# Two spare rows' sets for the empty tiles, a rope turn moved next to the keys' turns, and the last pair's output weights split between its two scalings

## What was changed

1. There are three blocks of spare rows instead of one. An empty tile at place 0 has column `PADCOL`, one at place 1 has `PADCOL + 1`, and their entries point to different rows. `t_new` is no longer set for empty tiles.
2. In the loop TensorE turns the rope queries of batch 1, half 0 ahead of the rope product of half 1, and VectorE does its parts in the same order; the two units change places in `BODY_NAMES`.
3. In the last pair ScalarE and VectorE split the output weights of place 0 before the inner rows are split, VectorE between its two scalings.
4. In the last group VectorE's split of expert 1's weights comes after the normalisation of the last probabilities. The second tile's first turn comes between the two products of the first pair. The spare rows are written after the rope turns of the prologue.

```diff
-ROWS = T + P
+SPARE = 3 * P
+ROWS = T + SPARE
...
-    t[:, C_PAD] = T + p
+    t[:, C_PAD:C_PAD + 3] = T + p[:, None] + np.array([0, P, 2 * P])
+    t[:, C_EMPTY] = PADCOL + p % 2
...
-    qr01 pv11 pt13 pv12 qr10 qt01 pv13 kvc qr11 qt10 xt0 krt qt11 qa0 qa1 qa2 xt1 qa3 lg qa4 qa5 rk
+    qr01 pv11 pt13 pv12 qr10 qt01 pv13 kvc qt10 qr11 xt0 krt qt11 qa0 qa1 qa2 xt1 qa3 lg qa4 qa5 rk
...  TensorE, group()
                     keys(u, r)
+                    rotary_turn(u, r, g + 1, 1, 0)
                     rotary(u, r, 1, 1)
-                    rotary_turn(u, r, g + 1, 1, 0)
...  TensorE, up(i, wait_weights, between=None)
                     ins.then_inc(h_full[s], 1)
+                    if s == 0 and between:
+                        between()
...
-                up(i, wait_weights)
+                up(i, wait_weights, (lambda: turn_tokens(1, 1, 0)) if first else None)
...
             idle_products(5, 2)
-            turn_tokens(1, 1, 0)
...  ScalarE, pair(..., last=False)
+                if last:
+                    wo_of_tile(0, i, first)
                 for s in range(2):
                     inner_turned(s, i)
-                for s in range(2):
+                for s in range(last, 2):
                     wo_of_tile(s, i, first)
...  VectorE, group()
-                if not more:
-                    split(1)
                 quarters(hs, u, r, "pt12")
                 if more:
                     latents_low(hs, u, r)
                 normalise(g, 1, 3)
+                if not more:
+                    split(1)
...
                     keys_low(hs, u, r, g + 1)
+                    rotary_low(hs, u, r, 1, 0)
                     rotary(u, r, g + 1, 1, 1)
-                    rotary_low(hs, u, r, 1, 0)
...
-            chain(dve.tensor_tensor(t_new[:, :], t_new[:, :], t_end[:, :], ALU.max))
...
-            dve.tensor_scalar(t_map[:, 2:3], t_map[:, 2:3], float(PADCOL), None, ALU.min).then_inc(map_made, 1)
+            dve.tensor_scalar(t_map[:, 2:3], t_map[:, 2:3], cst[:, C_EMPTY:C_EMPTY + 1], None, ALU.min).then_inc(map_made, 1)
...  VectorE, pair(..., last=False)
-                if not first:
+                if last:
+                    scaled(i, 1 - k, (0,))
+                    wo_of_tile(0, i)
+                    scaled(i, 1 - k, (1,))
+                elif not first:
                     scaled(i, 1 - k)
                 for s in range(2):
                     inner_turned(s, i)
-                for s in range(2):
+                for s in range(last, 2):
                     wo_of_tile(s, i)
...  GpSimd
-            spare_rows()
             for s in range(GB):
                 for half in range(2):
                     rotary(U_PRO, 0, 0, s, half)
+
+            spare_rows()
...
-            pool.tensor_copy(listed[:, PADCOL, :], prefill[:, 0, :]).then_inc(spare_ready, 1)
+            pool.memset(listed[:, PADCOL:PADCOL + 2, 1], 0).then_inc(spare_ready, 1)
+            pool.tensor_copy(listed[:, PADCOL:PADCOL + 2, 0], cst[:, C_PAD + 1:C_PAD + 3]).then_inc(spare_ready, 1)
```

More of the change, by code:

```diff
@@ L59 @@
 PADCOL = E * SLOTS
-C_ID, C_COS, C_SIN, C_KPOS, C_TOK, C_IOTA8, C_PAD, C_TILE, C_LANDED, C_END = (int(n) for n in np.cumsum(
-    [0, P, R, R, L + LOOKBACK, 4, 8, 1, 1, 1]))
+C_ID, C_COS, C_SIN, C_KPOS, C_TOK, C_IOTA8, C_PAD, C_TILE, C_LANDED, C_EMPTY, C_END = (int(n) for n in np.cumsum(
+    [0, P, R, R, L + LOOKBACK, 4, 8, 3, 1, 1, 1]))
 assert AHEAD <= P
@@ L317, in xattn_moe_program @@
         sb = maker(top)
-        listed = sb("listed", [P, PADCOL + 1, 2], I32)
+        listed = sb("listed", [P, PADCOL + 2, 2], I32)
         cnt_i = sb("cnt_i", [P, E], I32)
@@ L977, in turn_tokens, with up @@
                 ins.then_inc(xt_full[s], 1)
-            def up(i, wait_weights):
+            def up(i, wait_weights, between=None):
                 ex = [tile_expert(pe, i * 2 + s) for s in range(2)]
@@ L1254, in wo_of_tile, with pair @@
                 act.activation(wo_hi[s][:, :], wos[:, bass.ds(ex * WO, WO)], ACT.Copy).then_inc(wo_hi_done[s], 1)
-            def pair(i, wait_weights, first=False):
+            def pair(i, wait_weights, first=False, last=False):
                 if wait_weights:
@@ L1276, in _ @@
             pair(E - EARLY, True)
-            with act.Fori(E - EARLY + 1, PAIRS) as i:
+            with act.Fori(E - EARLY + 1, PAIRS - 1) as i:
                 pair(i, False)
+            pair(PAIRS - 1, False, last=True)
         @block.vector
@@ L1776, in wo_of_tile, with scaled, pair @@
                                   ALU.subtract).then_inc(wo_split[s], 1)
-            def scaled(n, k):
-                cols = [dve.value_load(col_of[0:1, bass.ds(n * 2 + (s - 2), 1)], min_val=0, max_val=PADCOL)
-                        for s in range(2)]
-                for s in range(2):
+            def scaled(n, k, places=(0, 1)):
+                cols = [dve.value_load(col_of[0:1, bass.ds(n * 2 + (s - 2), 1)], min_val=0, max_val=PADCOL + 1)
+                        for s in places]
+                for s, col in zip(places, cols):
                     dve.wait_ge(y_full[s], n)
                     wait(dve, y_added[s], n * 16 - 16)
-                    dve.tensor_scalar(ysb[s][k][:, :], Y_BANK[s][:, :], listed[:, bass.ds(cols[s], 1), 1].bitcast(F32),
+                    dve.tensor_scalar(ysb[s][k][:, :], Y_BANK[s][:, :], listed[:, bass.ds(col, 1), 1].bitcast(F32),
                                       None, ALU.mult).then_inc(y_done[s], 1)
-            def pair(i, k, first=False):
+            def pair(i, k, first=False, last=False):
                 for s in range(2):
@@ L1807, in _ @@
                 pair(i, i % 2, first=(i == 0))
-            with dve.Fori((E - EARLY + 1) // 2, PAIRS // 2) as m:
+            with dve.Fori((E - EARLY + 1) // 2, PAIRS // 2 - 1) as m:
                 for k in range(2):
                     pair(m * 2 + k, k)
+            pair(PAIRS - 2, 0)
+            pair(PAIRS - 1, 1, last=True)
             scaled(PAIRS, 1)
@@ L1825, in spare_rows @@
                 pool.wait_ge(spare_ready, 1)
+                half = SPARE // 4
                 for s in range(2):
-                    rows = slice(64 * s, 64 * s + 64)
-                    pool.dma_start(out[T + 64 * s:T + 64 * s + 64, :], zrow[rows, :]).then_inc(y_added[s], 16)
-                pool.dma_start(xn2_rows[T:ROWS, :], zrow[:, :]).then_inc(spare_st, 16)
+                    first = T + 2 * half * s
+                    pool.dma_start(out[first:first + 2 * half, :].rearrange("(p k) d -> p k d", k=2),
+                                   zrow[0:half, :].unsqueeze(1).to_broadcast([half, 2, D])).then_inc(y_added[s], 16)
+                pool.dma_start(xn2_rows[T:ROWS, :].rearrange("(p k) d -> p k d", k=3),
+                               zrow[:, :].unsqueeze(1).to_broadcast([P, 3, D])).then_inc(spare_st, 16)
             def spare_entries():
@@ L1899, in _ @@
             group(U_LAST, 0, G - 1, False)
-            pool.tensor_copy(listed[:, PADCOL, :], prefill[:, 0, :]).then_inc(spare_ready, 1)
+            pool.memset(listed[:, PADCOL:PADCOL + 2, 1], 0).then_inc(spare_ready, 1)
+            pool.tensor_copy(listed[:, PADCOL:PADCOL + 2, 0], cst[:, C_PAD + 1:C_PAD + 3]).then_inc(spare_ready, 1)
             pool.wait_ge(list_in, 16)
-            pool.wait_ge(spare_ready, 4)
+            pool.wait_ge(spare_ready, 5)
             pool.wait_ge(map_ready, 1)
@@ L1914, in pick @@
                 wait(pool, xt_full[s], turned)
-                col = pool.value_load(col_of[0:1, bass.ds(t, 1)], min_val=0, max_val=PADCOL)
+                col = pool.value_load(col_of[0:1, bass.ds(t, 1)], min_val=0, max_val=PADCOL + 1)
                 pool.tensor_copy(idg[s][k][:, :], listed[:, bass.ds(col, 1), 0]).then_inc(idg_ready, 1)
@@ L1940, in rows_of @@
                     wait(pool, y_added[s], n * 16 - 16)
-                    col = pool.value_load(col_of[0:1, bass.ds(n * 2 + (s - 2), 1)], min_val=0, max_val=PADCOL)
+                    col = pool.value_load(col_of[0:1, bass.ds(n * 2 + (s - 2), 1)], min_val=0, max_val=PADCOL + 1)
                     pool.tensor_copy(ids[s][k][:, :], listed[:, bass.ds(col, 1), 0]).then_inc(ids_ready[s], 1)
```

## What the kernel has to compute

```python
x = x + xattn(layernorm(x), ctx, itok, W...)     # x: 32 x 128 x 512
x = x + ffn(layernorm(x), w_gate, wi_0, wi_1, wo)
# xattn: 16 heads of 128 (+ 64 rope), latent keys and values of 128, queries through a latent of 192
#   q_rope = rope(q_c @ W_qr); k_rope = rope(kv_c @ W_kr)
#   scores = (q_nope.k_nope + q_rope.k_rope) / sqrt(192), kept where seg-8 <= key <= seg
#   out = softmax(scores) @ v @ W_o
# ffn: 8 experts of 256 hidden units, 2 chosen for each of the 4096 tokens
#   top, idx = top_k(x @ w_gate, 2); weights = softmax(top)
#   y[token] += weight * ((silu(x @ wi_0[e]) * (x @ wi_1[e])) @ wo[e])   # for each chosen e
```

## The kernel as it stood

| | before |
|---|---|
| time, median of 3 runs | 1623.59 us |
| profiled execution: its time | 1624.73 us |
| profiled execution: its span | 1623.0 us |
| PE busy | 1564.2 us (96%) |
| VectorE (DVE) busy | 1158.2 us (71%) |
| ScalarE (ACT) busy | 752.6 us (46%) |
| GpSimd (POOL) busy | 514.7 us (32%) |
| share of the chain that ended last: PE | 79% |
| share of that chain: DMA | 6%, of it `rows_out<-ysb,ids` 4% |

### Its profile

One profiled execution on the slowest core, in us unless ns is written; L12 is line 12 of the kernel. 1 busy time (PEld: TensorE's weight loads), 2 busy tenths in 40 slices (PEclk: granted clock), 3 DMA queues, 4 the chain that ended last, 5 costly groups with the idle time before them and its releaser, 6 DMA issues.

```text
span 1623.0 us, 32794 instructions
## 1 busy us (share of the span) xinstructions
PE 1564.2 (96%) x9689; PEld 1356.9 (84%) x9690; DVE 1158.2 (71%) x2413; ACT 752.6 (46%) x2001; POOL 514.7 (32%) x656
## 2 busy tenths in 40 slices
PE   8999999999999999999999999999996999999993
PEld 5889898898989898898989898988974888888882
DVE  7867777776877777776877777777763866666663
ACT  4645353535535353535535453535442544444441
POOL 2212112121212111221212111221203677777773
PEclk9999999999999999999999999999997999999997
DMA  9111111011111111011111011010305766666664
GB/s 326 34 49 55 39 39 52 32 45 40 38 45 58 34 44 52 32 45 39 39 45 58 32 45 52 32 45 19 111 27 165 192 117 110 113 108 109 103 112 69
DMA packets 71467, 113.74 MB, mean 70 GB/s; under 512 B 8336, under 2 KB 34192, under 8 KB 71440
## 3 DMA queue, kind: packets, MB, share of 16 engines
q0 software_dynamic: 18928, 39.66, 14.0%
q1 hardware_dynamic: 52512, 73.75, 13.5%
HBM read 76.89 MB, written 36.50 MB: 70 GB/s over the span
## 4 chain that ended last, share of the span: by engine, by line
PE 79%; DMA 6%; issue 4%; DVE 3%; POOL 3%; POOLq 3%; ACT 2%; DVEq 0%; SPq 0%; ACTq 0%
PE bank L633 21%; PE bank L634 21%; PE bank L635 21%; DMA rows_out<-ysb,ids 4%; PE bank L767 4%; PE bank L811 2%; PE bank L698 1%; PE bank L697 1%; PE bank L686 1%; PE bank L976 1%; POOLq L1915 1%; PE bank L802 1%; PE bank L677 1%; POOL idg L1916 1%; PE bank L676 1%
## 5 line engine op out<-in xcount | busy, mean ns | idle before, releaser
L1046 ACT ACTIVATE tT_hi<-bank 128x512 fp32r<-128x512 f32 x256 | 152.3, 595 | 228.1 <-PE bank L767 167.1
L1062 ACT ACTIVATE probs<-probs,negmax 128x128 f32<-128x128 f32 x512 | 199.0, 391 | 96.2 <-DVE negmax L1327 94.6
L1859 POOL TENSOR_TENSOR rotc<-rotc,rots 128x256 f32<-128x256 f32 x64 | 47.1, 736 | 577.6 <-DVE rots L1372 577.6
L1287 DVE TENSOR_TENSOR tT_lo<-bank,tT_hi 128x512 fp32r<-128x512 f32 x256 | 173.7, 685 | 48.9 <-ACT tT_hi L1046 46.5
L633 PE MATMUL bank<-Bo_hi,tT_hi 128*128 128x512 f32 x512 | 204.8, 400 | 0.2 <-DVE tT_lo L1287 0.2
L634 PE MATMUL bank<-Bo_lo,tT_hi 128*128 128x512 f32 x512 | 202.3, 395 | 0.0
L635 PE MATMUL bank<-Bo_hi,tT_lo 128*128 128x512 f32 x512 | 201.9, 394 | 0.0
L634 PE MATMUL bank<-kvT_lo,q_abs 128*128 128x128 f32 x512 | 141.4, 276 | 0.0
L635 PE MATMUL bank<-kvT_hi,q_abs 128*128 128x128 f32 x512 | 140.6, 275 | 0.0
L1953 POOL DMA_INDIRECT rows_out<-ysb,ids x72 | 119.3, 1656 | 65.5 <-issue 29.8
L1871 POOL DMA_INDIRECT lists<-entry,slot x64 | 63.5, 992 | 219.8 <-DVE tokid L1518 190.9
(11 more groups left out here) (247 smaller groups left out, 4506.8 us busy)
## 6 DMA issues: line engine op xcount, KB each, us to landing
xn<-x_t SPq DMA_DIRECT2D x16, 512.0 KB, 3.5
xin<-x SPq DMA_DIRECT2D x16, 512.0 KB, 4.3
x<-x SPq DMA_DIRECT2D x32, 256.0 KB, 2.7
rows_out<-x SPq DMA_DIRECT2D x32, 256.0 KB, 2.0
xn_rows<-xn SPq DMA_DIRECT2D x32, 256.0 KB, 2.0
wi<-L_ffn_wi SPq DMA_DIRECT2D x16, 512.0 KB, 4.6
xn<-ctx SPq DMA_DIRECT2D x15, 512.0 KB, 3.5
up_r<-W_up SPq DMA_DIRECT2D x4, 1024.0 KB, 13.5
```

Of the source, the lines that this page charges most:

```text
L1046: act.activation(dst, o[:, n0:n1], ACT.Copy).then_inc(hi_done, 1)
L1062: ins = act.activation(probs[:, h, :], probs[:, h, :], ACT.Exp, bias=negmax[:, h:h + 1], accum_out=rowsum[:, h:h + 1])
L1287: ins = dve.tensor_tensor(dst, o[p0:p1, n0:n1], hi_part.bitcast(F32), ALU.subtract)
L1859: pool.tensor_tensor(c_[:, :, 0:h], c_[:, :, 0:h], s_[:, :, h:R], ALU.subtract).then_inc(rot_done, 1)
```

## Timing with the edit

Change in run time: -0.91%.

The changed kernel takes 1608.92 us, the median of three runs (1608.67 to 1609.92), against 1623.59 us before: a ratio of 0.9909 (95% interval 0.989 to 0.9929), 14.7 us less. The profiled execution of it took 1608.92 us with a span of 1607.1 us. The profiled execution before stood 1.1 us above its median, so the two spans differ by 15.9 us.

A forecast was written before the change was run, and what follows sets the result against it. TensorE was taken to bound the kernel almost to its end, with the last 25 us belonging to the last tiles' adds. Gains of 11.7 and 0.8 us, the rest 0, made 12.5 us: 1611.1 us, range 1608.5 to 1613.8.

The forecast's parts named there:

- The tail: Last four adds, of empty tiles: with separate spare rows the two places run side by side, taking 11.7 us off the end.
- The earlier split of the last output weights: Last pair: data is ready sooner, but the adds don't wait for it, so nothing more is gained.
- The last group: TensorE's 1.78 us wait for the probabilities goes as the split moves away; part returns as a later low part: 0.8 us.
- The loop: Later rope product's bank frees about when TensorE wants it, against one matmul type change fewer: 0, within 2 us over 15 groups.
- the strongest way to slower: Loop: later rope sums stall TensorE before the last rope turn by over 0.85 us a group, ending at 1625 us; slower 0.02.
- The first pair: Start of the experts: the move there is hidden behind loading weights, with no gain counted.

## Afterwards

### Why the prediction was right, and which of its steps missed

The main cause is the ladder of landings at the end. Before, each of the four empty tiles' adds waited until the add just before it had landed, 4.6 to 5.5 us each, because all of them wrote the same spare rows. With spare rows for each place and without those cross waits the stretch from the second add of pair 34 (of 36; the empty tiles fill the two pairs behind it) to the last add fell from 23.28 to 11.30 us. With the waits alone put back, and the spare rows left apart, the kernel took 1619.86 us instead of 1608.92.

- **The tail, where the two places should add side by side, forecast at 11.7 us: right.** It gave 12.0 us in the traces. Place 1 waits for its own landings as forecast (4.87 and 4.77 us), and two adds in flight didn't slow each other enough to matter.
- **"The earlier split of the last output weights makes data ready sooner, but the adds don't wait for it: nothing more": wrong, by about 1 us.** The step took VectorE's scaled rows as ready before the landing. In the kernel before they were ready 10.1 us after the second add of pair 34 (1601.49 against 1591.36), and without the cross waits the landing that the last add waits for comes 10.0 to 10.8 us after it: a margin of 0.7 us at most, and read where TensorE's last products ran 0.23 us apart. In both kernels traced with the split in its old place and no cross waits, half of them or all ran 0.43 us apart. With the split put back alone the last scaled rows were ready at 1598.66, after the landing at 1597.88, and the stretch was 12.31 us instead of 11.30. The tail's 11.7 us came out about right, partly by luck, because the waits alone bring some 11 us and the split the last one.
- **The last group, where VectorE's weight split moves behind the normalisation, forecast at 0.8 us: mechanism right, term too small.** It brought 1.7 us. TensorE's 1.78 us of idle time ahead of the last probabilities' turn vanished, and of the later low part, for which the forecast took off 1 us, only some 0.15 us came back: it was ready at 1202.11, and the projection began at 1202.17, 0.39 us behind the product ahead of it instead of 0.23. With VectorE's weight split put back ahead of the normalisation the idle time was 1.76 us again, the stretch from the loop to the tile map 1.7 us longer (145.71 against 144.01), and the kernel took 1612.03 us.
- **The loop, where a rope turn goes ahead of a rope product, forecast at 0 within 2 us: wrong centre, inside the bound.** It costs 0.1 us a group, 1.2 us over the 13 groups between the marks: 73.37 us a group became 73.47, and 73.37 again with the order put back. The rope product waits for its bank until 629.71 in the group shown, and starts 0.13 us later behind the turn ahead of it than such a product does in the kernel before; the last rope turn waits for a sum that ends at 634.55. The change of matmul type that was saved didn't pay for both; the two weren't tried apart. The stall of over 0.85 us a group that was named as the strongest way to slower didn't come. (Its sum was off too: 15 groups of 0.85 us are 12.8 us, which ends at 1623.8 us and not at 1625.)
- **The first pair, where a token turn moves between two products, forecast as hidden behind loading weights: not settled.** The traces show 3.1 us less between the tile map and the second pair. Before, TensorE idled 2.51 us ahead of the first inner turn, and ten products after it ran 0.43 us apart; after, they ran 0.23 us apart, and 1.57 us of idle time stood ahead of the second tile's products instead. But with the turn put back the kernel took 1609.66 us, only 0.7 us more. The slow products came in all three kernels traced without the move and in one of five with it, so how much of the 3.1 us is the move's stays open.
- **The prologue, which has no term in the forecast: right, but for a reason that wasn't seen.** It took 128.55 us, before 128.48. The fill of the spare rows grew threefold. With the spare rows and the dropped waits alone, and this fill at its old place beside the first loads, the kernel took 1615.20 us and its prologue 3.4 us more. Of these, 1.0 us fits a load that the fill holds back; 1.1 us came in three kernels with the late fill too, and 1.5 us is the clock. The move of the fill most likely kept the first part out, which rests on one trace.

Against the forecast of 1611.1 us the time came out 2.2 us lower. The tail was 0.3 us better than its term and the last group 0.9 us better, the loop 1.2 us worse, so these three cancel. What is left lies where TensorE's clock fell or held, for which the forecast had no term: the start of the experts with 3.1 us less, and the 16 small logits' products of the last group, which took 2.76 us instead of 3.34. How much of that would come again in other executions stays open.

### What to carry to other kernels

Padding work that shares one dummy destination can become a serial chain at the end of a kernel. Look for equal gaps of one DMA landing each between the last instructions, ask which wait demands them, and give each stream a destination of its own. Once the longest chain is cut, re-price every wait that was slack beside it: here one with slack in the old tail became worth about 1 us, and the margin had been read where the clock was high. And where spare buffers grow, their fill is traffic; put it behind the first loads. Read a stage's cost from several traces before calling it a cause: the same prologue took 128.6 to 130.8 us here.

### What the runs showed of the hardware that was not expected

**Overlapping adds.** An indirect add of 128 rows of 2 KB into memory took 4.4 to 5.5 us from issue to landing among the last five of each trace, alone as well as with another one in flight (4.77 us for the one from 1592.90, with adds from 1589.86 and 1596.14 beside it). Over all 72 adds the median was 4.7 to 4.9 us by trace, and single ones took up to 8.3 us. The Trainium skill, page "DMA: Bandwidth & Descriptors", section "Anatomy of one DMA — SWDGE (gpsimd) path", fits a fixed 2.0 us and the bytes at 436 GB/s for a DMA of this path, which makes an estimate of 2.6 us for 256 KB. The measured adds take 1.7 to 2.1 times that, so the measurement decides.

**Why the waits can't simply be dropped.** The same page of the Trainium skill, section "Rules for kernel authors", says that an accumulating DMA reads its destination first and writes it later, and that another write landing in between is lost. No run here shows it: the kernels always kept adds to one row apart.

**A fill of 1.57 MB beside the first loads.** With it the load of `xn` landed 11.0 us after its issue, and 7.5 to 8.6 us after it in the seven other traces. TensorE's wait ahead of the products that need it was 2.75 us instead of 1.72.

**The clock differs between executions of nearly the same code.** The 16 small logits' products of the last group took 1.92 us in five of the traces, 2.76 in the changed kernel, and 3.34 and 3.32 in two others; each followed 0.80 and 0.79 us of idle time. Later, after idle times of 1.98 and 0.72 us, the first products of the second pair stood 0.43 us apart in one kernel, at a granted clock of 0.50. In the changed kernel, after 1.14 us, they stood 0.23 apart at a granted clock of 1.00. Those are the two levels of 1.2 and 2.4 GHz. In the tail the last twelve products kept a granted clock of 1.00 after 3.70 us of idle time in the kernel before, and fell to 0.50 on the way after 1.93 us in the changed one. The Trainium skill, page "TensorE: Matmul & The Clock Gate", section "What's actually happening", says that the window in which the gate looks at TensorE's activity runs freely and isn't reset when a kernel starts, so that the point of the change varies from run to run. The traces agree: it falls at different instructions in nearly the same code. In these traces it moved a span by 1.4 us at the logits' products (1.92 against 3.34) and by about 2 us at ten products of the second pair. A difference of 1 us is then read from marks inside a stretch, as the loop's was, and not from the time of the whole: 15 runs of the kernel before, beside four of the experiments, lay between 1621.15 and 1625.33 us.
